# First attention: the band's scratch rows hold their zeros and are read in one 4 KB piece per partition

### What is the reference?

```python
rel = jnp.arange(t)[None, :] - jnp.arange(t)[:, None]
rel_pos = jnp.clip(rel + ATT_SPAN, 0, 2 * ATT_SPAN - 1)          # ATT_SPAN = 64
p2c_pos = jnp.clip(-rel + ATT_SPAN, 0, 2 * ATT_SPAN - 1)
scores = jnp.einsum('bhqd,bhkd->bhqk', Q, K) * scale
c2p = jnp.einsum('bhqd,shd->bhqs', Q, pos_key) * scale
c2p = jnp.take_along_axis(c2p, rel_pos[None, None, :, :], axis=-1)
p2c = jnp.einsum('bhkd,shd->bhks', K, pos_query) * scale
p2c = jnp.take_along_axis(p2c, p2c_pos[None, None, :, :], axis=-1)
scores = scores + c2p + jnp.swapaxes(p2c, -1, -2)
probs = jax.nn.softmax(scores, axis=-1)
ctx = jnp.einsum('bhqk,bhkd->bhqd', probs, V)
x = _layernorm(x + attention(x)); x = _layernorm(x + ffn(x))     # then a second layer of the same form
```

### What was edited?

A scratch slot was 512 rows, one for each query, of 128 zeros, 128 values and 128 zeros. It becomes 128 rows, one for each partition: 128 zeros, and then for each of the four query tiles 128 values and 128 zeros. `corr` grows to 256 columns per tile, whose second half VectorE zeroes once before the stage begins, and ScalarE copies into the first half. The write moves 4 KB per partition (512 KB) in place of four times 512 bytes (256 KB); the read moves the same 512 KB as one piece of 4 KB per partition in place of four of 1 KB. In the opening only the first 128 columns of each scratch row are filled with zeros.

```diff
-PITCH_B = 3 * REL
+PITCH_B = REL + NT * 2 * REL
-        shear_b = dram("shear_b", [4, T, PITCH_B], F32)
+        shear_b = dram("shear_b", [4, 128, PITCH_B], F32)
-                        rows_b = shear_b.rearrange("s (n p) c -> p (s n) c", p=128)
-                        for at in (0, 2 * REL):
-                            sp.dma_start(rows_b[:, :, at:at + REL], zeros_of(4 * NT, REL)).then_inc(s_out, 16)
+                        sp.dma_start(shear_b[:, :, 0:REL].rearrange("s p c -> p s c"), zeros_of(4, REL)).then_inc(s_out, 16)
-                        n_out = 4 + 2 * NTERM + 6 + 6
+                        n_out = 2 + 1 + 2 * NTERM + 6 + 6
-                corr = [sb(f"corr{i}", [128, NT, REL]) for i in range(2)]
+                corr = [sb(f"corr{i}", [128, NT, wide]) for i in range(2)]
                 def shear_b_write(sp, h):
                     hold(sp, corr_copied, h.n + 1)
-                    dst = shear_b[h.slot % 4].rearrange("(n p) c -> p n c", p=128)[:, :, REL:2 * REL]
-                    sp.dma_start(dst, corr[h.slot % 2][:, :, :]).then_inc(b_written, 16)
+                    sp.dma_start(shear_b[h.slot % 4, :, REL:PITCH_B], corr[h.slot % 2][:, :, :].rearrange("p n r -> p (n r)")).then_inc(b_written, 16)
                 def shear_b_read(sp, h):
                     hold(sp, b_written, 16 * (h.n + 1))
-                    skew = bass.AP(shear_b.tensor, (h.slot % 4) * T * PITCH_B + REL,
-                                   [[PITCH_B - 1, 128], [128 * PITCH_B, NT], [1, wide]])
-                    sp.dma_start(band[h.slot % 2][:, :, :], skew).then_inc(band_in[h.slot % 2], 16)
+                    skew = bass.AP(shear_b.tensor, (h.slot % 4) * 128 * PITCH_B + REL, [[PITCH_B - 1, 128], [1, NT * wide]])
+                    sp.dma_start(band[h.slot % 2][:, :, :].rearrange("p n c -> p (n c)"), skew).then_inc(band_in[h.slot % 2], 16)
-                            sp.wait_ge(blank, BASE + 1 + unroll)
+                            sp.wait_ge(blank, BASE + 3 + unroll)
                             v.memset(tabs[0:RF, :, :], 0.0).then_inc(blank, 1)
+                            for i in range(2):
+                                v.memset(corr[i][:, :, REL:wide], 0.0).then_inc(blank, 1)
-                        nc.scalar.copy(corr[h.slot % 2][:, :, :], corr_bank[:, :].rearrange("p (n r) -> p n r", n=NT)).then_inc(corr_copied, 1)
+                        nc.scalar.copy(corr[h.slot % 2][:, :, 0:REL], corr_bank[:, :].rearrange("p (n r) -> p n r", n=NT)).then_inc(corr_copied, 1)
```

### What did one profiled run look like?

One profiled execution on the slowest core, in us unless ns is written; L12 is line 12 of the kernel. 1 busy time (PEld: TensorE's weight loads), 2 busy tenths in 40 slices (PEclk: granted clock), 3 DMA queues, 4 the chain that ended last, 5 costly groups with the idle time before them and its releaser, 6 DMA issues. The chain is left out here.

```text
span 2119.9 us, 44031 instructions
## 1 busy us (share of the span) xinstructions
PE 1726.0 (81%) x11670; PEld 1045.0 (49%) x11670; DVE 1470.8 (69%) x3508; ACT 1469.8 (69%) x2584; POOL 79.6 (4%) x102
## 2 busy tenths in 40 slices
PE   2306999999899999883771799999999994999998
PEld 1204555555555555551540465555665552445544
DVE  2635888888788888872883688888888882423422
ACT  2304888888888888881883699999999993223222
POOL 0000000000000000000540000000000000000000
PEclk9656999999999999996995799999999997999999
DMA  3966999999999999964697777777777763100100
GB/s 86 358 212 199 260 272 272 270 275 271 255 263 273 269 270 272 262 198 123 207 313 255 196 215 214 210 212 212 213 210 213 212 185 99 35 20 20 40 5 10
DMA packets 470636, 421.67 MB, mean 199 GB/s; under 512 B 35968, under 2 KB 392344, under 8 KB 470448
## 3 DMA queue, kind: packets, MB, share of 16 engines
q1 hardware_dynamic: 470576, 420.98, 68.4%
HBM read 232.47 MB, written 187.79 MB: 198 GB/s over the span
## 5 line engine op out<-in xcount | busy, mean ns | idle before, releaser
L818 ACT ACTIVATE a_prob<-bank,a_negmax 128x512 f32<-128x512 f32 x1024 | 737.7, 720 | 64.8 <-DVE a_negmax L750 63.2
L750 DVE TENSOR_REDUCE a_negmax<-bank 128x1 f32<-128x512 f32 x1024 | 699.5, 683 | 0.2 <-issue 0.2
L632 PE MATMUL bank<-a_ident,a_prob 128*128 128x128 f32 x4096 | 643.8, 280 | 57.5 <-ACT a_probt L825 48.0
L825 ACT COPY a_probt<-bank 128x512 f32<-128x512 f32 x1024 | 619.2, 605 | 81.6 <-PE bank L632 68.0
L632 PEld LDWEIGHTS bank<-a_ident,a_prob 128*128 128x128 f32 x4096 | 449.5, 141 | 177.3 <-issue 71.3
L742 DVE TENSOR_TENSOR bank<-bank,a_band 128x128 f32<-128x128 f32 (+3 forms) x1024 | 350.6, 343 | 101.7 <-PE bank L613 68.7
L611 PE MATMUL bank<-a_stks 65*128 65x192 bf16 (+7 forms) x1024 | 323.2, 316 | 10.4 <-ACT a_prob L818 10.2
L645 PE MATMUL bank<-a_probt,a_vs 128*32 128x512 f32 x2048 | 271.6, 604 | 15.0 <-ACT a_probt L825 15.0
L611 PEld LDWEIGHTS bank<-a_stks 65*128 65x128 bf16 (+1 forms) x1024 | 100.3, 98 | 231.4 <-ACT a_prob L818 202.0
L730 DVE COPY_PREDICATED bank<-a_mask,bank 128x128 f32<-128x128 uint32 (+1 forms) x512 | 139.5, 272 | 95.3 <-PE bank L617 95.0
L613 PE MATMUL bank<-a_stks 65*128 65x320 bf16 (+5 forms) x768 | 201.1, 262 | 0.0
(11 more groups left out here) (169 smaller groups left out, 1569.4 us busy)
## 6 DMA issues: line engine op xcount, KB each, us to landing
a_band<-shear_b SPq DMA_DIRECT2D x128, 512.0 KB, 4.7
shear_a<-a_keyside SPq DMA_DIRECT2D x128, 256.0 KB, 3.6
a_sheared<-shear_a SPq DMA_DIRECT2D x128, 256.0 KB, 4.6
shear_b<-a_corr SPq DMA_DIRECT2D x128, 256.0 KB, 4.8
shear_e<-a_corr SPq DMA_DIRECT2D x128, 256.0 KB, 2.3
a_band<-shear_e SPq DMA_DIRECT2D x128, 256.0 KB, 3.4
a_stks<-stack SPq DMA_DIRECT2D x128, 192.0 KB, 4.8
a_stks<-stack SPq DMA_DIRECT2D x128, 144.0 KB, 2.9
```

The costliest lines, as they stand in the source:

```text
L632: last = pe.transpose(turned_bank[k][:, n * 128:(n + 1) * 128], prob[h.slot % 2][:, n, k * 128:(k + 1) * 128], ident[:, :])
L750: v.tensor_reduce(negmax[h.slot % 2][:, n:n + 1], score[:, :], AX.X, ALU.max, negate=True).then_inc(maxed, 1)
L818: nc.scalar.activation(prob[h.slot % 2][:, n, :], score[:, :], ACT.Exp, bias=negmax[h.slot % 2][:, n:n + 1]).then_inc(exped, 1)
L825: nc.scalar.copy(probt[h.slot][:, k, :], turned_bank[k][:, :]).then_inc(copied, 1)
```

### How long did it take before?

| | |
|---|---|
| time, median of 3 runs | 2112.82 us (2112.26 to 2114.3) |
| the profiled execution | 2121.71 us, span 2119.9 us |
| TensorE busy | 1726.0 us (81%) |
| VectorE busy | 1470.8 us (69%) |
| ScalarE busy | 1469.8 us (69%) |
| transfers of SyncE's queue | 420.98 MB, 68.4% of 16 engines' span |
| granted TensorE clock, mean | 0.932 of full speed |

### Did it help?

Change in run time: +1.6%.

The changed kernel takes 2146.33 us (median of 4 runs, 2144.41 to 2159.6) where the kernel before took 2113.56 us beside it: ratio 1.0157, 95% interval [1.0132, 1.0182], 32.8 us slower. The profiled execution of before is one of its longer ones (2121.71 us), so the two traces show 24.1 us of it (spans 2119.9 and 2144.0 us), and the waits of before are those of a longer execution than the median.

What follows compares the result with a forecast made beforehand. The prediction took the scratch write's landing plus the band read's as the bound; 6 to 7 us fewer band waits, nothing for the zero fill and about 1 us for memsets made about 6 us less: 2107 us, range 2078 to 2145.

Steps and rivals of the forecast that it cites:

- the way from the write's issue over its landing to the read's landing: First attention, scratch trip: the path was taken as the write's landing plus the read's, 4.8 and 4.7 us.
- the 23.1 us of waits: First attention: VectorE's wait for the band over 30 heads of 106; all band waits scaled to 128 heads, 28 us.
- the 6 to 7 us: First attention: gain expected from a fifth to a quarter of all band waits, 28 us over 128 heads.
- the landings' sum falls slightly: Scratch write and band read of each head: their landings together were to fall by perhaps 0.3 us.
- 0.5 us more for the write: Scratch write, doubled to 512 KB: from 0.87 to 1.43 us, so landing some 0.5 us later.
- 0.4 us less for the read: Band read in 128 pieces of 4 KB: from 1.84 to 1.43 us, so landing some 0.4 us sooner.
- the rate of 367 GB/s: Rate for pieces of 2 KB, from the stack store's 378 GB/s at 1.03 share; gave 1.43 us each for write and read.
- The rival, volume at 2185 us: First attention: paying by the byte at 284 GB/s, 256 KB adds 0.92 us per head, 72 us in all; slower 0.35.
- the zero fill: Opening: shrinks from 2 MB, 6.9 us to landing, to 0.25 MB; counted as nothing, as it ran beside VectorE's table arithmetic.
- the two memsets: Opening, in front of the table loads: a cost of about 1 us.

### Why was the prediction wrong?

The prediction was 2107 us, 6 us faster, with a range of 2078 to 2145; the kernel took 2146.33 us against 2113.56 us, ratio 1.0157 with the interval [1.0132, 1.0182].

**The main cause.** The doubled scratch write makes SyncE's round longer than a head. In every head SyncE issues the band's read, then the scratch write of the next head, and it may not issue the next read before that write has landed. The write carries 256 KB of zeros more per head and lands 5.6 us after its issue instead of 4.8 us. With the issues the round then takes 6.20 us in the mean, where a head had taken 6.03 us. Before the change a round without other waits would have been about 5.3 us, an estimate from the landing of 4.8 us and the 0.5 us that the issues take back to back, so SyncE had some 0.7 us to spare. VectorE shows the loss as waits for the band, 72.4 us over 99 heads after 23.1 us over 30 heads, in a stretch of 640 us. With the write alone cut back to its values, and everything else of the change kept, the kernel took 2112.69 us, the old time. And lateness needs no bytes to cost this much: the old kernel with nothing added but a pause of SyncE of 0.84 us between the write's landing and the read's issue took 2147.88 us, with the same round of 6.20 us, 74.7 us of band waits and a transfer rate of 261 GB/s, below the 269 GB/s that it has without the pause.

**What bounds the stage: half right.** The prediction named the way from the write's issue over its landing to the read's landing. The write's landing was on the way that set the time. The read's landing was not: in the old kernel with the pause it was 4.3 us, 0.4 us shorter than the changed kernel's, and the time was the same. The prediction also valued the way by the 23.1 us of waits that the profile showed, as if it could lose no more than it could win. Shortening it wins next to nothing, because SyncE then waits for VectorE and ScalarE, 68.7 and 43.5 us before the change: with the write cut back both landings were 0.4 us shorter, the band waits fell to 9.2 us and the time stayed (0.9989 [0.9974, 1.0004]); with the read freed from the write (each head reads what was written for the head before it) the old kernel won 0.3%. Lengthening the round beyond a head costs in every head. So the 6 to 7 us that the prediction expected from shorter landings were not there to be had.

**The step that failed: "the landings' sum falls slightly".** The forecast was 0.5 us more for the write, 0.4 us less for the read, and a further gain for the write because it queues behind a shorter read. The sum rose instead, from 4.8 + 4.7 to 5.6 + 4.7 us. The term that was mis-sized is the doubled write. The long read by itself was sized rightly: with the write cut back it took 0.4 us off both landings (4.4 and 4.3 us). Beside that kernel the doubled write put 1.2 us on its own landing and 0.4 us on the read's; with reads of 1 KB as before it put on 0.9 and 0.1 us (5.7 and 4.8 us). So the halves do not add, and next to the doubled write little is left of the long read's gain. The forecast had taken the rate of 367 GB/s from a stretch in which the queue did nothing but store, while in this stage the same bytes share the queue with everything else. At the stage's own 284 GB/s, which is 267 GB/s at a share of 0.94, 256 KB is 0.92 us, an estimate nearer to what was measured; no run separates the bytes from the pieces, which grew from 512 bytes to 4 KB. The Trainium skill ("DMA: Bandwidth & Descriptors", section "Anatomy of one DMA — SWDGE (gpsimd) path") gives a fit for transfers that GpSimd issues, 2.0 us plus the bytes at 436 GB/s; by it, an estimate, 256 KB more would be 0.60 us. The runs here, issued from SyncE into a busy queue, show 0.9 to 1.2 us.

**The rival, volume at 2185 us, had the direction, not the size or the way.** This was the prediction's strongest case for a slower kernel: transfers that pay by the byte alone, at the old rate. They did not: the rate rose from 269 to 303 GB/s over the same stretch, and to 309 GB/s at a share of 0.93 when the read was freed from the write. The changed kernel with 128 KB per head fewer in another load had a share of 0.88 and was still at 2152.31 us. Volume does count, but by way of the landings: once the read no longer waits for the write just before it, the same 128 KB are worth 15.7 us (2131.73 to 2116.02 us), and the added bytes still cost 21.6 us (2110.10 to 2131.73 us), with the read's landing at 5.1 instead of 4.2 us. How the 32.8 us divide between SyncE's round and the landings that follow it can't be told as a sum, since the round counts only while it is longer than a head without it.

**The busy share misled.** A share of 0.98 in the changed kernel looks like a full queue. What held the band's read back in 100 of 103 heads was SyncE's wait for the write's landing, 179.3 us in all. The Trainium skill ("DMA: Bandwidth & Descriptors", section "Anatomy of one DMA — SWDGE (gpsimd) path") says that the transfer engines do not wait on semaphores, that the waiting is done by the issuing engine before it hands a transfer over; the trace agrees, the next band read being issued at 529.77 us, 5.9 us after the write at 523.85 us, with SyncE issuing nothing in the last 2.6 us.

**The opening.** The forecast was nothing for the zero fill and about 1 us for the two memsets. The fill shrank from 6.9 us to 2.5 us to landing and no gain from it is seen, as forecast; the first band read was issued 1.9 us later, 173.9 instead of 172.0 us.

**What stays open.** With the lighter load the changed kernel's round was no shorter, because single writes landed after more than 6.3 us (16 of 102); why they did is not known. Nor is it known why the zeros cost 12 and 28 us above the changed kernel when they are sent as a transfer of their own, right behind or right ahead of a write of the values alone, and by which way the added bytes cost 21.6 us once the read is freed.

### What carries over to other kernels?

Where one engine issues all transfers in order and a trip through memory (write, wait for its landing, read) comes round once per head, compare that round with the time of a head: here the slack was some 0.7 us, and 0.8 us more for the write used it up. A shorter round wins little, a longer one is paid in every head, so price each half by what it adds to its landing at the rate of the loaded stage. Longer pieces that add bytes to the half that is waited for lost here, and without added bytes they won no time that these runs show; zeros that lie still in the scratch rows are cheaper than zeros that travel. Whether bytes or lateness is the limit is tested most cheaply by a pause that moves nothing.

### What did the runs show of the hardware that was not expected?

A write did not land as soon as its own place in the queue would suggest: with 256 KB of zeros per head issued right behind it, the scratch write of 256 KB landed after 5.5 us, without them after 4.4 us (whether by the bytes behind it or by what they leave ahead of the next transfers is not shown). Pieces of 4 KB in place of 1 KB for the same 512 KB read went with a shorter landing of the write that shares the queue as well, 4.8 to 4.4 us, in scratch rows of the new layout. Fourteen semaphore increments held SyncE for 0.84 us. And the share of busy transfer engines did not tell how much more they could move: 0.98 at 303 GB/s in one kernel, 0.93 at 309 GB/s in another with the same transfers.
